# Gate logits as extra columns of the second attention's products, norm chains cut into steps, and feed-forward tiles normed one tile ahead

**Trace summary.** The page is one execution under the profiler, slowest core; times in us unless marked ns, Lnnn a source line. Parts: engine busy times, 40 slices in busy tenths (PEclk is TensorE's granted clock), DMA queues, the critical chain, the costliest instruction groups (busy, mean ns, idle before and its releaser), DMA issues. The chain is left out here.

```text
span 1163.1 us, 26777 instructions
## 1 busy us (share of the span) xinstructions
PE 964.5 (83%) x10797; PEld 633.9 (54%) x10798; DVE 651.2 (56%) x1589; ACT 385.5 (33%) x664; POOL 250.3 (22%) x228
## 2 busy tenths in 40 slices
PE   6388999999858688778989888999974799999992
PEld 4145666666622233445666565666664566666661
DVE  3547777677744547678687686876445322222220
ACT  1135555554303124334444343443211122222220
POOL 1110401010000002221212121210000255555552
PEclk9769999999959889889999898999955899999997
DMA  7210000000000000000000000000066033333334
GB/s 270 90 32 2 4 3 3 2 3 3 2 1 1 0 1 1 1 1 2 2 2 2 2 2 2 2 2 2 2 251 229 23 58 60 54 59 59 54 59 111
DMA packets 25730, 42.34 MB, mean 36 GB/s; under 512 B 6003, under 2 KB 19656, under 8 KB 25448
## 3 DMA queue, kind: packets, MB, share of 16 engines
q0 software_dynamic: 9408, 12.85, 6.9%
q1 hardware_dynamic: 13900, 25.45, 6.2%
q10 hardware_dynamic: 2316, 2.50, 0.6%
HBM read 28.22 MB, written 14.66 MB: 37 GB/s over the span
## 5 line engine op out<-in xcount | busy, mean ns | idle before, releaser
L602 DVE TENSOR_REDUCE nm<-s_ps 128x4 bf16<-128x220 f32 (+1 forms) x160 | 132.1, 842 | 87.2 <-PE s_ps L966 87.1
L823 ACT ACTIVATE prob<-st_ps 128x660 f32<-128x660 f32 (+1 forms) x128 | 110.1, 860 | 189.3 <-PE st_ps L997 189.3
L527 POOL TENSOR_TENSOR ru<-ru,rw 128x512 f32<-128x512 f32 x42 | 53.7, 1279 | 410.4 <-DVE rw L573 410.4
L1014 PE MATMUL ps_y<-prob,vblk 128*32 128x165 f32 (+2 forms) x1536 | 100.3, 290 | 3.4 <-DVE xT L610 2.6
L1014 PE MATMUL ps_y<-prob,ones_v 128*32 128x165 f32 (+2 forms) x1536 | 97.4, 284 | 0.0
L1486 POOL DMA_INDIRECT h_rows<-y_out,lane_add x49 | 77.4, 1580 | 89.4 <-DMA h_rows<-y_out,lane_add 79.1
L905 PE MATMUL ps_qk<-w_qk,xT 128*128 128x512 f32 x168 | 86.8, 641 | 2.2 <-DVE rw L573 1.8
L606 DVE RECIPROCAL rec<-ps_y 128x165 f32<-128x165 f32 x64 | 75.9, 1187 | 15.6 <-PE ps_y L1014 15.6
L1481 POOL DMA_INDIRECT x_in<-x_rows,lane_row x49 | 48.6, 991 | 137.5 <-POOLq L1285 118.6
L1014 PEld LDWEIGHTS ps_y<-prob,ones_v 128*32 128x32 f32 x1536 | 66.4, 111 | 10.9
L1014 PEld LDWEIGHTS ps_y<-prob,vblk 128*32 128x32 f32 x1536 | 56.5, 110 | 27.9 <-issue 8.1
(11 more groups left out here) (232 smaller groups left out, 1788.2 us busy)
## 6 DMA issues: line engine op xcount, KB each, us to landing
w<-in_w SPq DMA_DIRECT2D x16, 512.0 KB, 11.5
h<-in_txt SPq DMA_DIRECT2D x1, 2688.0 KB, 15.1
out<-h_rows SPq DMA_DIRECT2D x1, 2640.0 KB, 10.4
h_rows<-h SPq DMA_DIRECT2D x1, 2560.0 KB, 9.9
x_rows<-xhat_r SPq DMA_DIRECT2D x1, 2560.0 KB, 19.6
wide<-in_patches SPq DMA_DIRECT2D x3, 592.0 KB, 6.0
x_in<-x_rows,lane_row POOLq DMA_INDIRECT x49
h_rows<-y_out,lane_add POOLq DMA_INDIRECT x49, 3.8
```

The source lines that it names most:

```text
L527: nc.gpsimd.tensor_tensor(ru[t % NRU][:], ru[t % NRU][:], rw[t % 2][:], ALU.add).then_inc(roped, 1)
L602: nc.vector.tensor_reduce(y, x, AX.X, ALU.max, negate=True).then_inc(max_done, 1)
L823: nc.scalar.activation(prob[g % 2][:, :, 0:WE], st_ps[:, :, 0:WE], ACT.Exp, scale=HD ** -0.5).then_inc(exp_done, 1)
L1014: mm = nc.tensor.matmul(ps_y[r:r + 32, T * i + q0:T * i + q1], vblk[b % 2][:, c, u, :] if i == 0 else ones_v[:, :], prob[g % 2][:, j, o:o ...
```

**Timings so far.**

| | before |
|---|---|
| time, median of 3 | 1162.24 us |
| the profiled execution's own time | 1164.94 us |
| its span in the profile | 1163.1 us |
| busy: PE / DVE / ACT / POOL | 964.5 / 651.2 / 385.5 / 250.3 us |
| share of the span: PE / DVE / ACT / POOL | 83 / 56 / 33 / 22% |
| mean granted TensorE clock | 0.913 |

**Reference program.**

```python
h = concatenate([tokens(x), txt], axis=1)                 # 16 x 165 x 256
h = h + L0_attn(layernorm(h))                             # causal
h = h + L0_ffn(layernorm(h))                              # gelu, low rank
y = layernorm(h)
h = h + L1_attn(y)         # norms q, k, v inputs; radius = clip((y @ rh_w + rh_b) / 100, 0.5, 2); ... @ out_w + out_b
z = layernorm(h)
router_logits = z @ gate_w                                # 256 -> 8
top_logits, top_idx = top_k(router_logits, 2)
top_w = softmax(top_logits)
out = h + sum over the two experts of top_w * (silu(z @ w1[e]) @ w2[e])
```

**Patch.** The gate's logits are computed without waiting for the last norm: for a token, the logits are the norm's inverse deviation times `h` times the centred gate (gate less its column mean). The inverse deviation leaves the order of the logits as it is, so the search goes over the values without it, and only the difference for the softmax is multiplied by `rs`. These values are kept in 8 extra columns of `h` (`hx`): one part comes with the radius product of the second attention (9 columns in place of 1), one part with its output projection (264 columns in place of 256). Small products in the first attention's turn 2 prepare the centred gate, output weight times gate, and a bias row. In the routing, the norm chain runs after the search, ScalarE writes the normed rows and issues their DMAs in four parts; the transposes and gate products are gone. The norm chains become `norm_steps`, spread over slots of the first attention's last turns, of the feed-forward (`quiet`) and of turns 1 and 2 of the second attention, where the second norm's last level is split in two. In the feed-forward, a tile's `xhat` is issued before the tile ahead of it is copied in.

```diff
-        h = sb("h", [128, NT, D])
+        hx = sb("hx", [128, NT, D + NE])
+        h, hg = hx[:, :, 0:D], hx[:, :, D:D + NE]
...
-        LEVELS = ((2, 7, NT), (3, 7, NT))
+        LEVELS = ((2, 7, NT), (3, 7, 14, NT))
+        FIRST, SECOND = 15, 31
...
+        def norm_steps(lo, hi, o, level=None):
+            x, m, q, r, v, z = bst[:, o, :], mean[:, o], var[:, o], rs[:, o], vtmp[:, o], vtmp2[:, o]
...
+            for n in range(lo, hi):
+                if n:
+                    norm_link.hold()
...
+                elif n in (7, 10, 13, 21, 24, 27):
+                    norm_link.count(nc.vector.tensor_tensor(t, t, w, ALU.mult))
...
+        def gate_tensor(pe, i):
+            free(pe, "m")
...
+            elif i == 1:
+                pe.wait_ge(gate_ready, 2)
+                for n in range(KD):
+                    for k in range(KD):
+                        mm = nc.tensor.matmul(ps_m[:, NE * n:NE * n + NE], w_outT[:, k, 128 * n:128 * n + 128], w_rh[:, k, 1:1 + NE], start=(k == 0), stop=(k == KD - 1))
...
                 def residual(t):
                     dve.wait_ge(proj_done, t + 1)
-                    nc.vector.tensor_tensor(h[:, t, :], h[:, t, :], ps_m[:, 0:D], ALU.add).then_inc(resid_done, 1)
+                    nc.vector.tensor_tensor(hx[:, t, 0:DX], hx[:, t, 0:DX], ps_m[:, 0:DX], ALU.add).then_inc(resid_done, 1)
...
                 def radius(t):
                     dve.wait_ge(per_done, t + 1)
                     nc.vector.tensor_tensor(per[:, t:t + 1], ps_m[:, 0:1], ratio[:, t:t + 1], ALU.mult).then_inc(per_taken, 1)
+                    dve.wait_ge(inv_set, [t < n for n in LEVELS[1]].index(True) + 1)
+                    nc.vector.scalar_tensor_tensor(out=hg[:, t, :], in0=ps_m[:, 1:1 + NE], scalar=inv[:, t:t + 1], in1=gate_b[:, :],
+                                                   op0=ALU.mult, op1=ALU.add).then_inc(per_taken, 1)
...
-                            mm = nc.tensor.matmul(ps_m[:, 0:1], xT[:, k, f], w_rh[:, k, :], start=(k == 0), stop=(k == KD - 1))
+                            mm = nc.tensor.matmul(ps_m[:, 0:1 + NE], xT[:, k, f], w_rh[:, k, :], start=(k == 0), stop=(k == KD - 1))
                         mm.then_inc(per_done, 1)
-                        until("m", per_taken, t + 1)
+                        until("m", per_taken, 2 * t + 2)
...
-                        nc.tensor.matmul(ps_m[:, 0:D], xT[:, k, 128 * t:128 * t + 128], w_out[layer][:, k, :], start=(k == 0), stop=False)
+                        nc.tensor.matmul(ps_m[:, 0:DX], xT[:, k, 128 * t:128 * t + 128], w_out[layer][:, k, 0:DX], start=(k == 0), stop=False, skip_group_check=True)
...
+            def quiet(s, i, p):
+                k = 2 * i + p
+                if s == 0:
+                    if k == 0:
+                        dve.wait_ge(stat_done, NT)
+                    norm_steps(2 * k, min(2 * k + 2, FIRST), slice(18, NT))
+                elif s == 2 and k < 6:
+                    if k == 0:
+                        dve.wait_ge(stat_done_f, 3)
+                    norm_steps(6 * k, min(6 * k + 6, SECOND), slice(0, 3), normed[1])
+                elif s in (3, 5):
+                    o = slice(3, 7) if s == 3 else slice(7, 14)
+                    if k == 0:
+                        dve.wait_ge(stat_done_f, o.stop)
+                    norm_steps(4 * k, min(4 * k + 4, SECOND), o, normed[1])
+
+            xhat(0)
             for s in ffn_steps:
-                if s == 0:
-                    dve.wait_ge(stat_done, NT)
-                    row_norms(steps, cols=slice(18, NT))
...
                     for t in ts[i:i + 1]:
-                        xhat(t)
+                        if t + 1 < NT:
+                            xhat(t + 1)
                         x_in(t)
+                    quiet(s, i, 0)
                     for t in done[i:i + 1]:
                         residual(t)
+                    quiet(s, i, 1)
...
-                if s in (1, 2):
-                    lo, hi = (0, 3) if s == 1 else (3, 7)
-                    dve.wait_ge(stat_done_f, hi)
-                    row_norms(steps, second=True, cols=slice(lo, hi), level=normed[1])
-            dve.wait_ge(stat_done_f, NT)
-            row_norms(steps, second=True, cols=slice(7, NT), level=normed[1])
...
-                        row_norms(link)
-                        for t in range(NT):
-                            nc.vector.tensor_scalar(xr[:, t, :], h[:, t, :], mean[:, t:t + 1], rs[:, t:t + 1],
-                                                    ALU.subtract, ALU.mult).then_inc(xhat_ready, 1)
-                        dve.wait_ge(lg_done, NT)
-                        link(nc.vector.tensor_copy(lg[:, :, :], ps_y[:, 0:NT * NE].rearrange("p (t x) -> p t x", x=NE)))
...
-                            link(nc.vector.tensor_reduce(best[i][:, :], lg[:, :, :], AX.X, ALU.max))
+                            src = hg if i == 0 else lg[:, :, :]
+                            link(nc.vector.tensor_reduce(best[i][:, :], src, AX.X, ALU.max))
...
+                        row_norms(link)
+                        link(nc.vector.tensor_tensor(ex[:, :], best[1][:, :], best[0][:, :], ALU.subtract))
+                        nc.vector.tensor_tensor(ex[:, :], ex[:, :], rs[:, :], ALU.mult).then_inc(diff_done, 1)
                         dve.wait_ge(exp_done, 1)
...
+                        for lo, hi in ((0, 7), (7, 14), (14, full_tiles)):
+                            for t in range(lo, hi):
+                                nc.scalar.activation(xr[:, t, :], h[:, t, :], ACT.Identity, bias=nmr[:, t:t + 1], scale=rs[:, t:t + 1]).then_inc(xhat_ready, 1)
+                            act.wait_ge(xhat_ready, hi)
+                            act.dma_start(x_rows[128 * lo:128 * hi, :].rearrange("(t p) d -> p t d", p=128), xr[:, lo:hi, :]).then_inc(rows_written, 16)
...
-                            if i == 1 and s == B - 1:
-                                dve.wait_ge(first.stat_done, 18)
-                                row_norms(steps, cols=slice(0, 18))
+                            if i and s == B - 1:
+                                if i == 1:
+                                    dve.wait_ge(first.stat_done, 18)
+                                norm_steps(5 * i - 5, 5 * i, slice(0, 18))
...
+                            if s in (1, 2):
+                                k = 4 * (s - 1) + i
+                                if k == 0:
+                                    dve.wait_ge(stat_done_f, NT)
+                                norm_steps(4 * k, min(4 * k + 4, SECOND), slice(14, NT), normed[1])
                             slot(s, i)
```

More of the change, by code:

```diff
@@ L178, in build_program @@
         nmT = few(NC + 1, "nmT", [128, T], BF16)
-        w_qk, w_v, w_out = few(2, "w_qk", [128, KD, 2 * D]), few(2, "w_v", [128, KD, 2, PR, HD]), few(2, "w_out", [128, KD, D])
+        w_qk, w_v, w_out = few(2, "w_qk", [128, KD, 2 * D]), few(2, "w_v", [128, KD, 2, PR, HD]), few(2, "w_out", [128, KD, D + NE])
         b_v = few(2, "b_v", [128, KD, 7])
         cos_t, sin_t = few(2, "cos_t", [128, NT, HD]), few(2, "sin_t", [128, NT, HD])
-        w_rh = sb("w_rh", [128, KD, 1], F32, mid)
+        w_rh = sb("w_rh", [128, KD, 1 + NE], F32, mid)
+        b_out, gate_b, inv = sb("b_out", [128, KD, 1], F32, mid), sb("gate_b", [128, NE], F32, mid), sb("inv", [128, NT], F32, mid)
         nrm_w, nrm_bq, nrm_bk = sb("nrm_w", [128, KD, 2], F32, mid), sb("nrm_bq", [128, KD, 7], F32, mid), sb("nrm_bk", [128, KD, 7], F32, mid)
@@ L218, in build_program @@
         loads = {n: sem(f"loaded_{n}") for n in ("embed", "txt", "attn0", "rows", "late", "moe")}
-        steps = Chain(nc.vector, sem("steps"))
+        steps, norm_link = Chain(nc.vector, sem("steps")), Chain(nc.vector, sem("norm_link"))
         normed = [sem(f"normed_{l}") for l in range(2)]
@@ L264, in row_norms @@
                 last.then_inc(level, 1)
+        def norm_steps(lo, hi, o, level=None):
[3 more added lines that the diff above has]
+                    norm_link.hold()
+                y, t, w = (r, z, v) if n < 15 else (v, ratio[:, o], z)
+                if n == 0:
+                    norm_link.count(nc.vector.tensor_tensor(m, x[:, :, 1], x[:, :, 4], ALU.add))
+                    norm_link.count(nc.vector.tensor_tensor(v, x[:, :, 1], x[:, :, 4], ALU.subtract))
+                    norm_link.count(nc.vector.tensor_tensor(q, x[:, :, 2], x[:, :, 5], ALU.add))
+                elif n == 1:
+                    norm_link.count(nc.vector.tensor_tensor(v, v, v, ALU.mult))
+                    norm_link.count(nc.vector.tensor_scalar(m, m, 0.5, None, ALU.mult))
+                    norm_link.count(nc.vector.tensor_scalar(q, q, 1.0 / D, None, ALU.mult))
+                elif n == 2:
+                    norm_link.count(nc.vector.scalar_tensor_tensor(out=q, in0=v, scalar=0.25, in1=q, op0=ALU.mult, op1=ALU.add))
+                elif n == 3:
+                    norm_link.count(nc.vector.tensor_scalar(v, q, EPS, None, ALU.add))
```

(109 more changed lines are left out.)

7 lines of the change are left out of this document (3 added, 4 removed).

**After the run.** The edit saved 4.5% of the run time.

The kernel after takes 1109.2 us (median of 4 runs, 1108.08 to 1110.01), the kernel before 1162.0 us on the same chip (1160.45 to 1163.12). The ratio is 0.9546, 95% interval 0.9529 to 0.9562: 52.8 us less. The time lies in the range, near its lower end, and the gain is 13 us more than the 40 that were forecast.

A forecast was written before the change was run, and what follows sets the result against it. The prediction took a serial vector chain, then DMA, to bound the routing, and TensorE's waits for normed tiles the feed-forward: 1162 - 25 - 20 + 5 = 1122 us, range 1107 to 1136.

The forecast's parts named there:

- The routing, forecast at 25 us: Between second attention and experts: starting the top-2 search near 851.9 us shortens the serial vector chain; 25 us less.
- two conditions: Routing's end: vector chain through at about 889 us, and DMA of the normed rows landing around 891 us.
- The feed-forward, forecast at 20 us: Feed-forward: stepped norm chains and one tile of lead remove most of TensorE's 31.5 us of waits; 20 us less.
- two causes together: Feed-forward: norm chains block the vector engine and each tile is normed only just before its turn; 31.5 us of waits.
- The new work, forecast at 5 us: Attentions: 21 vector operations, eight more columns in 42 product groups, set-up products and last norm chain add 5 us.
- The strongest way to the slower side: Second attention: later bank release and longer vector queue cost over 2 us a tile, giving 1168 us; slower had chance 0.02.

**Why the prediction was right on the whole and too small.**

The forecast was 1122 us (1107 to 1136): 25 us from the routing and 20 from the feed-forward, less 5 for new work. The kernel took 1109.2 us.

The main cause of the measured 52.8 us: in the feed-forward, TensorE no longer stands still for normed tiles, and its clock stays up (34.6 us of the trace's 56.8, 24.7 of them idle time and 9.9 products at a higher clock), and in the routing the top-2 search no longer waits for the norm, the transposes and the gate products (24.05 us). Within the feed-forward the tile of lead (each tile is normed one tile ahead) is the larger part. With the lead alone added to the kernel before, the stretch from the end of the first attention to the feed-forward's 14th tile fell from 116.9 to 91.2 us in the profiled run, the fastest of five. With the lead taken out of the kernel after it rose from 82.3 to 104.9, with the norm chains put back in one piece only to 90.9.

- **The routing, forecast at 25 us: right within 1 us, by the mechanism that was named.** It went from 64.1 us (851.72 to 915.85) to 40.1 (818.85 to 858.93), 24 us. The forecast had two conditions, the vector chain about 37 us into the routing and the DMA of the normed rows some 2 us behind it. The trace has the chain through at 36.1 us, the DMA engines full until about 37, as before, and the gather at 40.1. Before, the gather started 1.0 us after the chain, now 4.0; so the wait for the DMA costs some 3 us, an estimate from these two gaps. The gain comes with the gate part of the change (the logits as extra columns, and the routing as changed): in the four traces that have it the gather starts 40.9 us after the statistics of the second attention's last tile, in the four without it 65.0 us after. With the gate part alone and the feed-forward put back as it was, the kernel took 1148.3 us, 1.5% less than before.
- **The feed-forward, forecast at 20 us: the mechanism was right and the size wrong; this is the step that failed.** The prediction took 31.5 us of waits for normed tiles and cut them to 20 because other latencies would show. They did, at 6.6 us of waits left in front of the transposes, but the idle time still fell by 24.7. What was left out is the clock. In the kernel before the granted clock fell from 1.0 to 0.5 in the stalls behind the norm chains, and the products after them took 1.87 us for four in place of 1.02. With the waits gone the same 294 products took 74.0 us in place of 83.9. So the 20 us that were forecast measured 34.6: 4.7 us more from the waits, and 9.9 from the clock, for which there was no term. That the clock is a cause of its own is shown by the kernel before with added transposes in its waits: the vector engine's order stayed, the products took 73.0 us, and the kernel took 1154.5 us against 1163.3 (ratio 0.9921, 0.9895 to 0.9946). The Trainium skill ("TensorE: Matmul & The Clock Gate", Part 1: The HAM clock gate) puts it so: "the default state is throttled, and activity releases the throttle". The trace agrees, with 0.5 behind the stalls and 1.0 where they were filled. That the time lies in the range all the same is owed to the range's width.
- **What removes the waits.** The prediction named two causes together, the norm chains that block the vector engine and the late norming of each tile, and did not say which weighs more. The three long stalls, 17 us of the 31.5, all stood behind norm chains, and so I first took the chains for the main cause; that was wrong. With the chains in one piece and the lead kept, the kernel took 1114.8 us; with the chains in steps and no lead, 1132.4. A chain holds the vector engine. TensorE stood still because the norm of the tile it wanted next was queued behind the chain; with one tile of lead that norm is ahead of it, and a chain of 6.6 us (363.88 to 370.49 in that run) passes beside a group's products.
- **The new work, forecast at 5 us: 6.2 us of cost, of which 4.5 came back elsewhere.** The kernel after is 2.0 us behind at the first attention's first tile and 5.0 at its third; the 3.0 us between are the small gate products in its turn 2. The 21 more vector operations and eight more columns in the second attention cost about 1 us: from its first tile to its 20th the gain goes from 33.09 to 31.85, nearly all of it ahead of the second tile (32.04 there). The strongest way to the slower side, over 2 us a tile, did not come about. The later start belongs to the change as well: in the four traces of kernels with the gate part the first tile of the first attention stands at 113.98 to 116.02 us, in the four without at 109.25 to 112.87. Its size is not fixed by one pair, since two traces with the same code up to there, the kernel before and the lead alone, are 3.6 us apart; what makes it up is not shown. Against these costs, the rest of the first attention gave back 2.55 us, the end of the feed-forward 0.9 and the second attention's last tile 1.0. The 2.55 us do not come from cutting the chains: with the chains in one piece the first attention took 182.4 us from its third tile to its last, after the change 182.8, before it 185.4.

Together: 24.05 (routing) + 34.6 (feed-forward to its 14th tile) + 2.55 + 0.9 + 1.0 (the three that came back) - 4.97 (up to the first attention's third tile) - 1.2 (second attention) - 0.1 (experts) = 56.8 us, the difference of the two spans. The medians differ by 52.8; the profiled execution of before is 2.9 us over its median, that of after 1.1 under its own.

What stays open: 7 us between the runs of the lead alone (1134.6 for one, 1141.4 to 1141.9 for four), and 9 between those without the lead (1123.4 for one, 1132.3 to 1133.1 for three). They go with the mean granted clock (0.928 against 0.911 or 0.912, and 0.943 against 0.929 to 0.931), but each kernel has one trace.

**What to carry to other kernels.**

Where an in-order engine feeds another and also runs long chains of small operations, let what the other engine wants next be issued one step ahead of the chain: that hides both its own latency and most of the chain, and was worth more here than cutting the chain into pieces (taken out alone, the lead cost 1.6% of the time and the pieces 0.3%). Price a stall of TensorE twice, by the wait and by the clock behind it: compare the same products' mean time in stretches with and without stalls. When a serial chain is taken out, look at once at what else must have ended there, as the DMA did in this routing, since it caps the gain.

**What the runs showed of the hardware that was not expected.**

- Work that computes nothing can pay: 162 added transposes, 23.3 us of TensorE's time, made the kernel 0.8% faster, because they stood in waits and the products behind them ran at the full clock, 2.4 GHz, and not at 1.2.
- A smaller filling, 60 added transposes in the three long stalls alone, brought no time that could be told from the kernel before (ratio 0.9983, 0.9962 to 1.0004): in the longest stall its products ended 4.2 us ahead of the tile, and the granted clock was at 0.5 again when the tile came.
- The DMA engines moved 407 to 414 GB/s with a busy share of 1.03 to 1.04 in windows of 4 and 6 us while weights and normed rows ran together in the routing. The Trainium skill gives a fabric ceiling of 435 GB/s ("DMA: Bandwidth & Descriptors", Specifications); the trace stays 5% under it.
